# Rows on all partitions by a line in DRAM and a broadcast read instead of TensorE transposes; own instruction lists for the first and last pair

## The edit

The transposes for `v_row`, `rz_row` and `rows` and their copies are gone. SyncE writes each column element by element into a line of 512 numbers in DRAM and reads the line back to all 128 partitions. `v_row` and `rz_row` have one buffer for each element of a pair. The first pair (with all of step 0) and the last pair have lists of calls of their own, the steps between them are written out instead of looped, and the calls in a step stand in another order on every engine. Weights are loaded and split by halves, w_lang first, all on VectorE and ScalarE. Left out below are the lists `start` of the compute engines and those of ScalarE and GpSimd.

```diff
--- before.py
+++ after.py
@@ -4,7 +4,7 @@
 
 
 def adjacency_two_layer_kernel(nc: bass.Bass, x, adj, adj_ext, bm, w_lang, w_grav, w_v, w_o_t,
-                               gate_logit, log_sigma, out):
+                               gate_logit, log_sigma, out, v_line, rz_line, rn_line):
...
-        ae_f = h2[:, 0, :, 0:CE]
+        ae_f = k_f[:].rearrange("p b t n -> p (b t n)")[:, 0:CB * CE].rearrange("p (t n) -> p t n", t=CB)
+
+        w_dram = (w_v, w_o_t, w_lang, w_grav)
+        w_f = (keep[:].rearrange("p b t n -> p (b t) n"), x1[:].rearrange("p b t n -> p (b t) n"), p_f[:],
+               h2[:].rearrange("p b t n -> p (b t) n"))
+        w_hi, w_lo = (z_hi, v_hi, ht_hi, tg_hi), (z_lo, v_lo, ht_lo, tg_lo)
...
-        def run(eng, start, step, finish):
-
-
-
-
-
+        def run(start, step, last):
             start()
-            step(0, False, True, True)
-            with eng.Fori(1, PAIRS - 2) as i:
-                step(i, True, True, True)
-            step(PAIRS - 2, True, True, False)
-            step(PAIRS - 1, True, False, False)
-            finish()
+            for i in range(1, PAIRS - 1):
+                step(i, i < PAIRS - 2)
+            last()
...
+            def load_weight(k, c):
+                m = slice(2 * c, 2 * c + 2)
+                sp.dma_start(w_f[k][:, m], w_dram[k].rearrange("(t p) n -> p t n", p=128)[:, m]
+                             ).then_inc(s_w[k][c], 16)
+            def ahead_load(p, b):
+                sp.wait_ge(s_x1, 2 * p - 2 + b + 1)
+                load(p, b)
+            def v_out(p, b):
+                sp.wait_ge(s_cols, 2 * p + b + 1)
+                sp.dma_start(v_line[b].rearrange("(j p) -> p j", p=128), col_v[:, b], allow_slow_non_contiguous=True
+                             ).then_inc(s_vline[b], 16)
+            def v_back(p, b):
+                sp.wait_ge(s_vline[b], 16 * p + 16)
+                sp.wait_ge(s_pf, 8 * p)
+                sp.dma_start(v_row[:, b], v_line[b:b + 1].to_broadcast([128, N])).then_inc(s_vrow[b], 16)
+            def rz_out(p, b):
+                sp.wait_ge(s_zinv, 2 * p + b + 1)
+                sp.dma_start(rz_line[b].rearrange("(j p) -> p j", p=128), z_inv[:, b], allow_slow_non_contiguous=True
+                             ).then_inc(s_rzline[b], 16)
+            def rz_back(p, b):
+                sp.wait_ge(s_rzline[b], 16 * p + 16)
+                sp.wait_ge(s_y, 4 * p)
+                sp.dma_start(rz_row[:, b], rz_line[b:b + 1].to_broadcast([128, N])).then_inc(s_rz[b], 16)
+            def rn_out(i):
+                sp.wait_ge(s_rn, 2 * i + 2)
+                sp.wait_ge(s_rows, 16 * i)
+                sp.dma_start(rn_line[0].rearrange("(j p) -> p j", p=128), r_norm[:].rearrange("p b t -> p (b t)"),
+                             allow_slow_non_contiguous=True).then_inc(s_rnline, 16)
+            def rn_back(i):
+                sp.wait_ge(s_rnline, 16 * i + 16)
+                sp.wait_ge(s_mrn, 2 * i)
+                sp.dma_start(rows[:], rn_line.to_broadcast([128, 2 * C])).then_inc(s_rows, 16)
 
...
             def start():
+                load(0, 0)
+                load_ae()
+                load(0, 1)
+                load_weight(2, 0)
+                load_bm()
+                load_weight(2, 1)
+                load_weight(1, 0)
+                load_weight(3, 0)
+                load_weight(0, 1)
+                v_out(0, 0)
+                load_weight(0, 0)
+                v_back(0, 0)
+                load_scalars()
+                load_weight(3, 1)
+                load_weight(1, 1)
...
+            def step(i, ahead):
                 p = i + 1
-                for b in range(2):
-                    if late:
-                        store(i - 1, b)
-                    if ahead:
-                        sp.wait_ge(s_x1, 2 * p + b + 1)
-                        load(p + 1, b)
-
-            def finish():
+                v_out(p, 0)
+                v_back(p, 0)
+                store(i - 1, 0)
+                rz_out(p, 0)
+                rz_back(p, 0)
+                v_out(p, 1)
+                v_back(p, 1)
+                if ahead:
+                    ahead_load(p + 1, 0)
+                rz_out(p, 1)
+                store(i - 1, 1)
+                rz_back(p, 1)
+                rn_out(i)
+                if ahead:
+                    ahead_load(p + 1, 1)
+                rn_back(i)
...
             def mask_scaled(i, b):
-                pool.wait_ge(s_rows, i + 1)
+                pool.wait_ge(s_rows, 16 * i + 16)
                 for t in range(CB):
-                    last = pool.tensor_tensor(k_f[:, b, t], adjz[:, t], rows[:, b], ALU.mult)
+                    last = pool.tensor_tensor(k_f[:, b, t], adjz[:, t], rows[:, b * C:(b + 1) * C], ALU.mult)
                 last.then_inc(s_mrn, 1)
 
             def inverse_norm(i, b):
                 pool.wait_ge(s_sqlm, 2 * i + b + 1)
+                pool.wait_ge(s_rnline, 16 * i)
...
-            def v_rows(p, b):
-                act.wait_ge(s_vt, 2 * p + b + 1)
-                act.wait_ge(s_pf, 8 * p + 4 * b)
-                copy(v_row[:], L0_BANK[1][:]).then_inc(s_vrow, 1)
...
-            def rz_rows(p, b):
-                act.wait_ge(s_rzt, 2 * p + b + 1)
-                act.wait_ge(s_y, 4 * p + 2 * b)
-                copy(rz_row[:], L0_BANK[1][:]).then_inc(s_rz, 1)
...
-            def row_copy(i):
-                act.wait_ge(s_bc, i + 1)
-                act.wait_ge(s_mrn, 2 * i)
-                copy(rows[:].rearrange("p b n -> p (b n)"), ROW_BANK[:]).then_inc(s_rows, 1)
...
-            def weight_high(k):
-
-                src = (keep, x1, p_f, keep)[k][:]
-                act.wait_ge(s_w[k], 16)
-                copy((z_hi, v_hi, ht_hi, tg_hi)[k][:], src if k == 2 else src.rearrange("p b t n -> p (b t) n")
-                     ).then_inc(s_chi, 1)
+            def weight_high(k, c):
+                m = slice(2 * c, 2 * c + 2)
+                act.wait_ge(s_w[k][c], 16)
+                copy(w_hi[k][:, m], w_f[k][:, m]).then_inc(s_whi[k], 1)
...
             def adj_h(p, b, j):
+                if p == 0 and j == 0:
+                    pe.wait_ge(s_ae, 2)
                 if j == 0:
                     pe.wait_ge(s_hlo[0], 2 * p + b + 1)
                     pe.wait_ge(s_hlo[1], 2 * p + b + 1)
@@ -662,7 +791,8 @@
                 if j == 0:
                     pe.wait_ge(s_zinv, 2 * p + b)
                 elif j == 1:
-                    pe.wait_ge(s_rz, 2 * p + b)
+                    pe.wait_ge(s_hab, 8 * p + 4 * b)
+                    pe.wait_ge(s_qk, 8 * p + 4 * b)
...
-            def v_to_row(p, b):
-                pe.wait_ge(s_cols, 2 * p + b + 1)
-                for j in range(NB):
-                    mm = column_to_row(L0_BANK[1][:, j * 128:(j + 1) * 128], col_v[:, b, j:j + 1])
-                mm.then_inc(s_vt, 1)
...
-            def rz_to_row(p, b):
-                pe.wait_ge(s_zinv, 2 * p + b + 1)
-                pe.wait_ge(s_vrow, 2 * p + b + 1)
-                for j in range(NB):
-                    mm = column_to_row(L0_BANK[1][:, j * 128:(j + 1) * 128], z_inv[:, b, j:j + 1])
-                mm.then_inc(s_rzt, 1)
...
-            def rows_of(i):
-                pe.wait_ge(s_rn, 2 * i + 2)
-                pe.wait_ge(s_zlo, 8 * i + 8)
-                for b in range(2):
-                    for t in range(CB):
-                        mm = column_to_row(ROW_BANK[:, b * C + t * 128:b * C + (t + 1) * 128], r_norm[:, b, t:t + 1])
-                mm.then_inc(s_bc, 1)
-
             def k_transpose(i, b):
                 pe.wait_ge(s_k, 4 * i + 2 * b + 2)
                 if b:
                     pe.wait_ge(s_ktlo, 2 * i + 1)
+                else:
+                    pe.wait_ge(s_dist, 2 * i + 2)
...
+            def step(i, ahead):
                 p = i + 1
-                if l0:
-                    adj_h(p, 0, 0)
-                if late:
-                    other_grav(i - 1, 0)
-                h2_transpose(i, 0, late)
-                if late:
-                    other_grav(i - 1, 1)
-                h2_transpose(i, 1, late)
-                h2_transpose(i, 2, late)
-                if l0:
-                    adj_h(p, 0, 1)
-                h2_transpose(i, 3, late)
-                if l0:
-                    adj_h(p, 0, 2)
-                    adj_h(p, 0, 3)
+                other_grav(i - 1, 0)
+                adj_h(p, 0, 0)
+                adj_h(p, 0, 1)
+                h2_transpose(i, 0, True)
+                other_grav(i - 1, 1)
+                adj_h(p, 0, 2)
+                h2_transpose(i, 1, True)
+                adj_h(p, 0, 3)
+                h2_transpose(i, 2, True)
+                q_row(p, 0)
+                h2_transpose(i, 3, True)
                 z_lang(i, 0)
-                if l0:
-                    q_row(p, 0)
+                v_block(i, 0)
+                k_transpose(i - 1, 0)
                 z_lang(i, 1)
-                if l0:
```

(351 more changed lines are left out.)

662 lines of the change are left out of this document (337 added, 325 removed).

## The computation

```python
def _L0_gnn_ref(x, wq, wk, wm, bm):
    q = jnp.einsum('c,bcn->bn', wq, x)
    k = jnp.einsum('c,bcn->bn', wk, x)
    scores = q[:, None, :] + k[:, :, None]
    scores = jnp.where(scores > 0, scores, NEG_SLOPE * scores)
    att = jax.nn.softmax(scores, axis=-1)
    agg = jnp.einsum('bcn,bmn->bcm', x, att)
    out = jnp.einsum('oc,bcm->bom', wm, agg) + bm[None, :, None]
    return jax.nn.relu(out)

def _L1_gnn_ref(h, causal_mask, W_lang, W_grav, W_V, W_O, gate_logit, log_sigma):
    z_l, z_g, v = h @ W_lang.T, h @ W_grav.T, h @ W_V.T
    zn = z_l / norm(z_l)
    A_l = jnp.maximum(jnp.einsum('bnd,bmd->bnm', zn, zn), 0.0) * not_eye
    d2 = jnp.maximum(sq + sq.T - 2.0 * jnp.einsum('bnd,bmd->bnm', z_g, z_g), 0.0)
    A_g = jnp.exp(-d2 / (2.0 * sigma * sigma)) * not_eye
    K = w_l * row_stochastic(A_l * causal_mask) + (1.0 - w_l) * row_stochastic(A_g * causal_mask)
    return (K @ v) @ W_O.T

h = jnp.maximum(_layernorm(x), 0.0)
x = x + _L0_gnn_ref(h, wq, wk, adj, bm)
h = jnp.maximum(_layernorm(x), 0.0)
x = x + _L1_gnn_ref(h, adj, W_lang, W_grav, W_V, W_O, gate_logit, log_sigma)
```

## Baseline

| | |
|---|---|
| median of 3 executions | 1167.43 us (1167.33 to 1169.34) |
| profiled execution, own time | 1167.44 us |
| profiled execution, span of the trace | 1165.7 us |
| PE busy | 1120.7 us (96%), 6576 matmuls |
| DVE busy | 924.9 us (79%) |
| ACT busy | 591.4 us (51%) |
| POOL busy | 334.7 us (29%) |
| chain that ended last | PE 90%, DVE 5%, issue 2% |
| hardware DMA queue | 38.41 MB, 9.3% of 16 engines' span |
| granted TensorE clock, mean | 0.987 |

### Its profile

The page is one execution under the profiler, slowest core; times in us unless marked ns, Lnnn a source line. Parts: engine busy times, 40 slices in busy tenths (PEclk is TensorE's granted clock), DMA queues, the critical chain, the costliest instruction groups (busy, mean ns, idle before and its releaser), DMA issues.

```text
span 1165.7 us, 21358 instructions
## 1 busy us (share of the span) xinstructions
PE 1120.7 (96%) x6576; PEld 979.2 (84%) x6576; DVE 924.9 (79%) x2747; ACT 591.4 (51%) x1162; POOL 334.7 (29%) x369
## 2 busy tenths in 40 slices
PE   3979999999999999999999999999999999999994
PEld 2868888888888888888888888888888888888783
DVE  5677788878878887887888788788878878887644
ACT  4444554645455464545546454644645465463432
POOL 3322422412242241324224132323313232331201
PEclk8989999999999999999999999999999999999997
DMA  5010001100010100010010000101000010100000
GB/s 203 4 35 19 19 19 37 36 36 18 36 36 18 39 33 36 18 36 36 18 48 24 36 18 36 36 18 54 18 36 18 36 36 18 54 19 19 1 37 36
DMA packets 20522, 38.74 MB, mean 33 GB/s; under 512 B 1424, under 2 KB 2064, under 8 KB 20496
## 3 DMA queue, kind: packets, MB, share of 16 engines
q1 hardware_dynamic: 20496, 38.41, 9.3%
HBM read 21.63 MB, written 16.78 MB: 33 GB/s over the span
## 4 chain that ended last, share of the span: by engine, by line
PE 90%; DVE 5%; issue 2%; ACT 1%; DMA 0%; SPq 0%; POOL 0%; DVEq 0%; POOLq 0%; ACTq 0%
PE bank L648 27%; PE bank L650 27%; PE bank L649 27%; PE bank L654 3%; DVE ht_lo L974 3%; PE bank L781 2%; PE bank L705 2%; PE bank L807 1%; PE bank L722 1%; DVE hab L1009 1%; DMA sig<-log_sigma_dram 0%; DVE qk L1008 0%; DVE bn L987 0%; DVE v_lo L974 0%; DVE g_g L1129 0%
## 5 line engine op out<-in xcount | busy, mean ns | idle before, releaser
L277 POOL TENSOR_TENSOR rstd<-var,minus_half 128x2 f32<-128x2 f32 x64 | 59.3, 927 | 456.0 <-DVE var L1001 456.0
L648 PE MATMUL bank<-ht_hi,z_hi 128*128 128x256 f32 x512 | 146.1, 285 | 0.0
L649 PE MATMUL bank<-ht_lo,z_hi 128*128 128x256 f32 x512 | 144.8, 283 | 0.0
L650 PE MATMUL bank<-ht_hi,z_lo 128*128 128x256 f32 x512 | 144.7, 283 | 0.0
L362 ACT ACTIVATE z_hi<-bank 128x512 fp32r<-128x512 f32 x128 | 75.7, 592 | 112.0 <-PE bank L650 112.0
L974 DVE TENSOR_TENSOR z_lo<-bank,z_hi 128x512 fp32r<-128x512 f32 x128 | 86.7, 688 | 48.6 <-ACT z_hi L362 48.6
L648 PE MATMUL bank<-p_hi,ha_hi 128*128 128x512 f32 x256 | 104.5, 408 | 0.0
L648 PE MATMUL bank<-wov_hi,ht_hi 128*128 128x512 f32 x256 | 103.2, 403 | 0.0
L650 PE MATMUL bank<-wov_hi,ht_lo 128*128 128x512 f32 x256 | 100.8, 394 | 0.0
L650 PE MATMUL bank<-p_hi,ha_lo 128*128 128x512 f32 x256 | 100.3, 392 | 0.0
L649 PE MATMUL bank<-wov_lo,ht_hi 128*128 128x512 f32 x256 | 100.1, 391 | 0.0
(11 more groups left out here) (166 smaller groups left out, 3171.7 us busy)
## 6 DMA issues: line engine op xcount, KB each, us to landing
x_in<-x_dram SPq DMA_DIRECT2D x32, 512.0 KB, 3.5
out_dram<-keep SPq DMA_DIRECT2D x32, 512.0 KB, 2.8
keep<-w_v_dram SPq DMA_DIRECT2D x1, 1024.0 KB, 8.2
x<-w_o_t_dram SPq DMA_DIRECT2D x1, 1024.0 KB, 10.4
p_f<-w_lang_dram SPq DMA_DIRECT2D x1, 1024.0 KB, 12.5
keep<-w_grav_dram SPq DMA_DIRECT2D x1, 1024.0 KB, 5.4
h<-adj_ext_dram SPq DMA_DIRECT2D x1, 258.0 KB, 3.9
adjz<-adj_dram SPq DMA_DIRECT2D x1, 256.0 KB, 4.3
```

The costliest lines, as they stand in the source:

```text
L277: pool.tensor_tensor(rstd[:, j], var[:, j], minus_half[:], ALU.pow).then_inc(s_rstd[layer], 1)
L648: pe.matmul(o, a_hi, b_hi, start=first, stop=False)
L649: pe.matmul(o, a_hi, b_lo, start=False, stop=False)
L650: return pe.matmul(o, a_lo, b_hi, start=False, stop=last)
```

## Measured

Slower: a run takes 34.9% more time than it did.

| | before | after |
|---|---|---|
| median | 1167.95 us (4 executions) | 1573.73 us (1570.37 to 1585.49, 4 executions) |
| ratio | | 1.349, 95% interval 1.3419 to 1.3561 |
| profiled execution, span | 1165.7 us | 1572.9 us |

The change makes the kernel slower by about 406 us. First the page of after: busy times, the two lines of TensorE's busy share and clock in 40 slices, and the chain that ended last by engine (PEld is TensorE's loading of weights; a q behind an engine is its sequencer).

What follows compares the result with a forecast made beforehand. TensorE was taken to bound the middle of the run, busy for 699.15 of 700 us. The sum was 1167.4 - 35 (transposes) - 12 (start) - 7 (end) + 10 (new waits) = 1123 us, between 1102 and 1150.

Steps and rivals of the forecast that it cites:

- the detour through DRAM: Rows v_row, rz_row, rows: a store of 512 single elements plus a broadcast read, off TensorE, estimated at 5 to 8 us.
- 10 us of new waits: Middle of the run: small waits of 0 to 1 us on each of about 30 batch elements, 10 us lost.
- The transposes: On TensorE: 320 column-to-row transposes removed; four hold the queue 0.44 us, so 80 groups give back about 35 us.
- The new lists: New call order: a total() stands behind 10 to 13 us of matmuls hiding p_make and p_total only in part.
- The ends: First pair starts behind two small loads, pair 1 filling gaps: 12 us back; last pair's first work overlapped: 7 us.
- a rival: DRAM rows outlast covering matmuls, or k_transpose waits for k_f: 2.7 us idle per 30 elements, 80 us, 1193 us; slower 0.06.

## Looking back

### Why the prediction was wrong

The prediction was 1123 us, between 1102 and 1150, and faster with a chance of 0.91. The kernel took 1573.7 us, 1.349 times the time before.

**The step that failed** is the price of the detour through DRAM, a store of 512 single numbers and then a broadcast read. The prediction put 5 to 8 us on store plus read, hidden in part behind matmuls, 10 us of new waits in all, and nothing on what the store does to other transfers. The 5 to 8 us came from a load of 128 numbers that landed in 5.07 us at the start; it gave no price for a store of 512. Measured were 8.3 to 10.1 us for the store and 4.7 to 4.8 us for the read (medians), 13 to 15 us together, and other transfers were held up too. With both, the 10 us became 407 us.

**The main cause of the measured outcome** is the form of the 80 scattered stores: each is cut into 512 pieces of 4 bytes. With nothing changed but the layout of the lines in DRAM, so that a store is 128 pieces of 16 bytes, the stores landed in 1.4 us and the kernel took 1166.9 us instead of 1573.7 us. That is within 1.4 us of a run with no such store at all (1165.6 us).

**What the stores cost splits in two.** With all stores made but no read waiting for one, the kernel took 1418.2 us; with no store, 1165.6 us. So about 155 us is the wait for the landing, and about 253 us is what the stores do to the transfers beside them. Each of the two runs is one execution, and the split holds for taking away the wait first; the other order was not run. A store of 512 KB, issued 0.4 us behind a scattered one, took 12.6 us instead of 2.8, ScalarE could not overwrite its buffer, and TensorE idled 7.1 us. A broadcast read issued 2.1 us ahead of a scattered store took 10.4 us instead of 4.8, and TensorE idled 6.6 us. The prediction counted only the wait for the landing. In one stretch the DMA engines did nothing while such a store was under way. These are windows of the changed kernel (stretch, length, clock, DMA share, GB/s); the store was issued at 690.09 and landed at 699.9 us:

```profile
691.00:693.00 2.00, 1.00 0.48 132
693.00:700.00 7.00, 0.94 0.00 0
```

The bytes of the first line are nearly all those of the 256 KB read ahead of it. The last 7 us have no packet of either transfer, and yet the read landed only at 698.3 us. The Trainium skill, DMA: Bandwidth & Descriptors, section Anatomy of one DMA, says of DMAs that GpSimd issues that the semaphore can fire only when the write is confirmed, and that this "can cause a surprisingly long delay especially when the write target is HBM". The 7 empty microseconds would fit that, though SyncE issued these DMAs, and the 16-byte pieces, with the same target, had 1.4 us in all. The same page's Specifications give 512 bytes as the least transfer for full rate, below which it becomes a read-modify-write. Both sizes here are below that, and they differ by a factor of six, so the bound alone does not explain the outcome. Why 4 bytes and 16 bytes differ so much was not settled: the number of pieces and their size changed together, and so did their places, since only with 4-byte pieces do neighbouring numbers in DRAM come from different partitions.

**The clock adds to the idle time.** Against the run with 16-byte pieces the same 6256 matmuls are busy for 1227 instead of 1098 us, and idle time rises from 68 to 346 us: 129 + 278 = 407 us. The mean clock is 0.88 instead of 0.98; it was still 0.50 right behind the 7.1 us of idle time that ended at 730.86 us (stretch, length, PE busy, clock, DMA share, GB/s):

```profile
731.00:735.00 4.00, 4.00 (x10) 0.50 0.18 9
```

**The transposes were worth less than said.** The prediction gave 35 us for 320 of them, at 0.44 us for four. With the transposes and their copies left out of the old lists, the steps written out and the rows filled by broadcast reads that wait for no store, the kernel took 1146.4 us, so they are worth 21.4 us. TensorE still bounds the middle: it is busy for 96% of that run. Against the kernel before its busy time fell by 25.9 us and its idle time rose by 5.3 us; why the busy time fell by less than 35 us was not followed further.

**The new lists give that back.** The prediction took them to be no slower in the middle. They are: with the same transposes in them the kernel took 1211.6 us, 43.7 us above before. Without any they took 1165.6 us, 19 us above the old lists without any. What the trace shows of it is a wait of 1.6 us in each step for the low part of the last transposed block of `h`, no longer covered by matmuls of layer 0, with a slower clock behind some of them. Putting those matmuls back took that wait away but made another of 2.6 us appear ahead of the transposes of `k_f`, at 1180.4 us. No order that covers both waits was found, so how much of the 19 us each of them costs stays open.

**The ends.** 12 us were forecast at the start and 7 at the end. In the run without stores the first inverse norm came at 124.8 us instead of 132.9, so 8 us at the start, and from those of the last pair but one to the end it took 85.5 us instead of 84.4, so nothing at the end. In the changed kernel itself the stores turned both into losses: the first inverse norm came at 174.9 us, 42 us late, and the end took 99.3 us, 15 us more.

The prediction named a rival, rows that arrive later than the matmuls ahead of them cover, at 1193 us. It is the right mechanism for the smaller part, the 155 us, and put at 80 us. It left out the transfers held up beside the stores and the clock.

### What to carry to other kernels

Price a DMA by its pieces and by what it does to its neighbours, not by its bytes: 2 KB in 512 pieces took 8 to 10 us and made a 512 KB store issued behind it take four times as long, while 2 KB in 128 pieces took 1.4 us. If a column must become a row by way of DRAM, let each partition's values stand side by side in the line and find an order of the data in which that is right; no run here has one. Work taken off the bounding engine is only worth its full time if the calls around it still cover each other's waits; measure the removal and the new order one at a time.

### What the runs showed of the hardware

- A store of 128 partitions x 4 floats took 1.4 us in pieces of 16 bytes and 8.3 to 10.1 us in pieces of 4 bytes (medians). Of one of the latter, 9.8 us long, the last 7 us have no packet.
- Broadcast reads of 256 KB for `v_row` and `rz_row` behind a 4-byte store landed in 9.0 and 12.8 us, without any such store in 3.3 us (medians), though they did not depend on it. One that was issued 2.1 us ahead of such a store took 10.4 us.
- In the run without stores the idle time of some 2 us from 552 us was followed by a granted clock of 0.52, the like idle time from 484 us by one of 1.00.
